# A graph layer with top-2 experts: the second expert bias added by VectorE from a spread table, and a node stage with prefetch

### Which function is being tuned?

```python
# graph layer, x normalised: n = 3125, H = 8 heads of C = 32
xs_j, xd_i = x_src[src], x_dst[dst]                     # edges, and one loop per node
alpha = leaky(sum(xs_j * att_src[etype]) + sum(xd_i * att_dst[etype]))
a = exp(alpha - segment_max(alpha, dst)[dst])
a = a / segment_sum(a, dst)[dst] * ew
out = segment_sum(xs_j * a, dst) + bias
h = layernorm(out + x) * ln1_g + ln1_b
x = x0 + layernorm(h + gelu(h @ ffn_W1.T + ffn_b1) @ ffn_W2.T + ffn_b2) * ln2_g + ln2_b
# expert layer, on layernorm(x) = xn
vals, idx = top_k(xn @ gate_w + gate_b, 2)
w = softmax(vals)
y_e = relu(xn @ w1[e] + b1[e]) @ w2[e] + b2[e]          # for the two experts of a node
x = x + layernorm(xn + sum(w * y_e)) * gamma + beta
```

### What does the change do?

The second expert bias: a table of the 16 bias rows is spread over all partitions (4096 floats each), VectorE adds the tile's row as it moves the product out of the bank, and TensorE's pick product with its preparation is gone. VectorE loads the tile's expert number into a register for it.

The node stage: weights, vectors and the first rows are loaded during the edge stage, and GpSimd adds the first bias to two groups there; VectorE makes the first group's self product; the order of the norms, square roots, gate turns and gate products at the end of the stage differs. Beta and gamma are loaded with the gate weights, beta is added behind the first eight gathers of the expert loop, and the gain of the last normalisation is applied block by block.

```diff
             def _(sp):
+                    if n == TURNED:
+                        sp.wait_ge(s_ready, 1)
+                        sp.dma_start(fw1, ...).then_inc(s_fw, 16)
+                        sp.dma_start(fw2, ...).then_inc(s_fw, 16)
+                        sp.dma_start(fb1, a["ffn_b1"]).then_inc(s_fw, 16)
+                        for i in range(6):
+                            sp.dma_start(vecs[:, i, :], ...).then_inc(s_vec, 16)
+                        rows_in(sp, 0, own_in[0], scratch["xs"]).then_inc(s_nin[0], 16)
+                sp.wait_ge(s_sum, (LOTS - RING // 2) * LOT)
+                for g in range(EARLY_GROUPS):
+                    rows_in(sp, g, xln[:, of_group(g), :], scratch["xln"]).then_inc(s_nin[g], 16)
             def _(g):                                  # edge stage, GpSimd, behind the gathers
+                g.wait_ge(s_vec, 16 * 6)
+                g.wait_ge(s_nin[0], 32)
+                g.wait_ge(s_nin[1], 16)
+                for i in range(EARLY_GROUPS):
+                    g.tensor_tensor(xln[:, of_group(i), :], xln[:, of_group(i), :], spread(vecs[:, 0, :], GROUP), ALU.add).then_inc(s_biased, 1)
...
                 p.wait_ge(s_self, 1)                   # node stage, GpSimd
-                own_part(0)
+                p.wait_ge(s_hs, 1)
                 for g in range(GROUPS):
                     if g + 1 < GROUPS:
                         own_part(g + 1)
...
+                        if g == GROUPS - 1 and f == 3: # node stage, ScalarE, among the Gelus
+                            root(GROUPS - 2, 1, s_var2, s_std2)
+                            root(GROUPS - 3, 2, s_var3, s_std3)
...
                         v.wait_ge(s_nin[0], 32)        # node stage, VectorE, first group
-                        v.wait_ge(s_vec, 16 * 6)
-                        link(v.tensor_tensor(xln[:, rows, :], xln[:, rows, :], spread(vecs[:, 0, :], GROUP), ALU.add))
-                        v.wait_ge(s_own, 1)
+                        v.wait_ge(s_biased, EARLY_GROUPS)
+                        link(v.tensor_tensor(got..., own_in[0]..., wself..., ALU.mult))
...
+                second_norm(GROUPS - 2)                # node stage, VectorE, end
+                third_norm(GROUPS - 3)
+                third_norm(GROUPS - 2)
+                residual(GROUPS - 1)
+                second_norm(GROUPS - 1)
+                third_norm(GROUPS - 1)
+                for c in range(GROUPS):
                     choose(c)
...
+                for g in range(GROUPS - 2):            # node stage, TensorE, end
+                    pe.wait_ge(s_gtc, 3 * (g + 1))
+                    gate_turn(g + 1)
+                    gate(g)
...
                         for j in range(WBUFS):         # expert stage, loads
                             first_weights(sp, 0, j)
+                        sp.dma_start(biases.rearrange("p e d -> p (e d)"), a["ebias"]....to_broadcast([P, EXPERTS * D])).then_inc(s_bias2, 16)
...
                 with v.Fori(0, TURNS) as i:            # expert loop, VectorE
                     for j in range(TURN):
+                        e, = numbers(nc, v, texp[0:1, bass.ds(i * TURN + j, 1)], EXPERTS - 1)
                         take(v, s_eofree)
                         take(v, s_ey)
-                        v.tensor_copy(eout[:, j % OUTS, :], banks[6 + j % 2][:, 0:D]).then_inc(s_eyc, 1)
-                        picked(i, j + 2)
+                        v.tensor_tensor(eout[:, j % OUTS, :].unsqueeze(1), banks[6 + j % 2][:, 0:D].unsqueeze(1),
+                                        biases[:, bass.ds(e, 1), :], ALU.add).then_inc(s_evicted, 1)
+                        take(v, s_evicted)
+                        v.sem_inc(s_eyc, 1)
+                        v.sem_inc(s_eyfree, 1)
...
-                    take(pe, s_epick)                  # expert loop, TensorE
-                    pe.matmul(prod, epick[:, j % PICKS, :], bparts[:, :], start=True, stop=False)
                     take(pe, s_er, KE)
+                    take(pe, s_eyfree)
...
-                sp.dma_start(gamma, ...).then_inc(s_gamma, 16)   # combine, behind the row loads
...
-                s.wait_ge(s_gamma, 32)                 # combine, ScalarE
+                s.wait_ge(s_eps, 1)
...
-                        gp.tensor_tensor(yn[:, rows, :], yn[:, rows, :], spread(gamma, GROUP), ALU.mult).then_inc(s_gain9, 1)
+                    for b in range(g * GROUP, (g + 1) * GROUP):
+                        gp.wait_ge(s_nr9, b + 1)
+                        gp.tensor_tensor(yn[:, b, :], yn[:, b, :], gamma, ALU.mult).then_inc(s_gain9, 1)
```

More of the change, by code:

```diff
@@ L55 @@
 TILES_AHEAD = TILES + 2
-PARTS = 3
-QUAD = 32
 GROUP = 5
@@ L501, in build @@
         dlane = at(o, LOTS)[0:H]; o += LOTS
+        early_at = o
         tkey = at(o, LOTS, P); o += LOTS * P
@@ L505, in build, with spread, of_group, rows_in @@
         assert o <= WIDE_AT, o
+        o = early_at
+        fw1 = at(o, KD, F); o += KD * F
+        fw2 = at(o, KF, D); o += KF * D
+        vecs = at(o, 6, D); o += 6 * D
+        fb1 = at(o, KF); o += KF
+        own_in = [at(o, GROUP, ROW)]; o += GROUP * ROW
+        assert o <= ARENA, o
+        xln = at(2 * BLOCKS * D, BLOCKS, D)
+        EARLY_GROUPS = 2
+        assert (2 * BLOCKS + EARLY_GROUPS * GROUP) * D <= RING * LOT * SUMS
+        s_nin = [sem(f"node_rows_loaded{g}") for g in range(GROUPS)]
+        s_fw = sem("ffn_weights_loaded")
+        s_vec = sem("row_vectors_loaded")
+        s_biased = sem("first_group_biased")
+        def spread(vec, n=BLOCKS):
+            return vec.unsqueeze(1).to_broadcast([P, n, D])
+        def of_group(g):
+            return slice(g * GROUP, (g + 1) * GROUP)
+        def rows_in(sp, g, buf, src):
+            return sp.dma_start(buf, src.rearrange("(t p) d -> p t d", p=P)[:, of_group(g), :])
         def heads_of(r, s0, s1):
@@ L861, in build @@
         gturn = at(o - KF * GT, 2, KD * GROUP, P)
-        h1in = at(o, 2, GROUP, ROW); o += 2 * GROUP * ROW
+        own_in.append(at(o, GROUP, ROW)); o += GROUP * ROW
+        assert o <= acc_at, o
+        o = acc_at + BLOCKS * SUMS
         logits = at(o, BLOCKS, EXPERTS); o += BLOCKS * EXPERTS
-        assert o <= ARENA
+        assert o <= early_at
         top = kind[:, 0:BLOCKS * 8].rearrange("p (b n) -> p b n", n=8)
@@ L869, in build @@
         gb = neglocal[:, KD * EXPERTS:(KD + 1) * EXPERTS]
+        gamma = neglocal[:, (KD + 1) * EXPERTS:(KD + 1) * EXPERTS + D]
         beta = src_at[:, 0:D].bitcast(fp32)
         DOWN_BANKS = 3
-        s_nin = [sem(f"node_rows_loaded{g}") for g in range(GROUPS)]
         s_x0in = sem("x_rows_loaded")
-        s_fw = sem("ffn_weights_loaded")
-        s_vec = sem("row_vectors_loaded")
         s_self = sem("self_weights_ready")
@@ L914, in _ @@
             def _(sp):
[L915 to L920, removed]
+                for g in range(1, GROUPS):
                     if g >= 2:
                         sp.wait_ge(s_own, g - 1)
[L923 to L928, removed]
+                    rows_in(sp, g, own_in[g % 2], scratch["xs"]).then_inc(s_nin[g], 16)
+                    if g == 1:
+                        sp.dma_start(x1, a["x"].rearrange("(t p) d -> p t d", p=P)).then_inc(s_x0in, 16)
+                    if g >= EARLY_GROUPS:
+                        rows_in(sp, g, xln[:, of_group(g), :], scratch["xln"]).then_inc(s_nin[g], 16)
                 sp.dma_start(gw, a["gate_w"].rearrange("(k p) n -> p k n", p=P)).then_inc(s_gw, 16)
@@ L931, in _ @@
                 sp.dma_start(beta, a["evecs"][1:2, :].to_broadcast([P, D])).then_inc(s_gw, 16)
+                sp.dma_start(gamma, a["evecs"][0:1, :].to_broadcast([P, D])).then_inc(s_gw, 16)
                 for g in range(GROUPS):
@@ L946, in own_part @@
                     own = h1[:, rows, :].rearrange("p t (h c) -> p (t h) c", c=C)
-                    loaded = h1in[:, g % 2, :, :].rearrange("p t (h c) -> p (t h) c", c=C + 2)[:, :, 0:C]
+                    loaded = own_in[g % 2].rearrange("p t (h c) -> p (t h) c", c=C + 2)[:, :, 0:C]
                     self_weights = wself[:, rows, :].rearrange("p t h -> p (t h)").unsqueeze(2).to_broadcast([P, GROUP * H, C])
[L949 to L952, removed]
+                    if g >= EARLY_GROUPS:
+                        link.also(p.tensor_tensor(xln[:, rows, :], xln[:, rows, :], spread(vecs[:, 0, :], GROUP), ALU.add))
                     link(p.tensor_tensor(own, loaded, self_weights, ALU.mult))
@@ L970, in _ @@
                         p.wait_ge(s_x0in, 16)
[L971 to L976, removed]
+                    p.tensor_tensor(x1[:, of_group(g), :], x1[:, of_group(g), :], spread(vecs[:, 4, :], GROUP), ALU.add).then_inc(s_shift, 1)
                 link.close()
@@ L996, in turned_copies, with gate_copies @@
                                      ACT.Copy).then_inc(s_ftc, 1)
+                def gate_copies(g):
+                    for q in range(3):
+                        s.wait_ge(s_gt, 3 * g + q + 1)
```

(132 more changed lines are left out.)

69 lines of the change are left out of this document (11 added, 58 removed).

### Where does the old version spend its time?

One profiled execution on the slowest core, in us unless ns is written; L12 is line 12 of the kernel. 1 busy time (PEld: TensorE's weight loads), 2 busy tenths in 40 slices (PEclk: granted clock), 3 DMA queues, 4 the chain that ended last, 5 costly groups with the idle time before them and its releaser, 6 DMA issues. The chain is left out here.

```text
span 1248.0 us, 18090 instructions
## 1 busy us (share of the span) xinstructions
PE 993.0 (80%) x4932; PEld 803.7 (64%) x4933; DVE 754.5 (60%) x1974; ACT 551.0 (44%) x1338; POOL 654.8 (52%) x621
## 2 busy tenths in 40 slices
PE   4946778878787887868707999998549999999873
PEld 3725566656566665656505777777429999999763
DVE  7455888888787888878879545747761111111127
ACT  1477666657566566664003233431114333333313
POOL 4177777777777777777028430100344555555205
PEclk9966887878787788878757999997559999999987
DMA  5655545555555555454083100000486666676363
GB/s 171 210 191 146 177 147 179 147 177 150 175 176 149 164 160 180 146 179 111 3 248 124 49 0 0 21 22 22 147 264 184 209 204 211 202 204 202 106 210 103
DMA packets 94133, 183.16 MB, mean 147 GB/s; under 512 B 13083, under 2 KB 56426, under 8 KB 90730
## 3 DMA queue, kind: packets, MB, share of 16 engines
q1 hardware_dynamic: 66426, 105.70, 26.0%
q0 software_dynamic: 26624, 75.80, 21.3%
q10 hardware_dynamic: 1008, 0.79, 0.3%
HBM read 160.35 MB, written 21.89 MB: 146 GB/s over the span
## 5 line engine op out<-in xcount | busy, mean ns | idle before, releaser
L554 POOL DMA_INDIRECT arena<-xs_t,src_at x416 | 400.5, 963 | 153.1 <-issue 117.0
L794 PE MATMUL bank<-arena 128*128 128x273 f32 x832 | 300.5, 515 | 28.0 <-issue 26.4
L794 PEld LDWEIGHTS bank<-arena 128*128 128x128 f32 x832 | 195.5, 249 | 80.2 <-issue 30.6
L593 DVE TENSOR_TENSOR arena<-arena,bank 128x273 f32 x416 | 181.4, 436 | 70.7 <-PE bank L794 49.1
L707 ACT ACTIVATE arena<-lane,neglocal 128x128 f32<-128x128 f32 x416 | 131.8, 387 | 109.8 <-PE bank L794 109.7
L1569 DVE COPY arena<-bank 128x256 f32<-128x256 f32 x64 | 27.2, 424 | 218.6 <-DVEq L75 218.6
L1684 PE MATMUL bank<-arena 128*128 128x128 f32 x1024 | 126.6, 277 | 0.0
L1434 POOL DMA_INDIRECT y_t<-arena,row_out x64 | 63.1, 986 | 112.9 <-POOLq L75 103.1
L1684 PEld LDWEIGHTS bank<-arena 128*128 128x128 f32 x1024 | 121.3, 194 | 0.1
L1700 PE MATMUL bank<-arena 128*128 x512 | 121.2, 379 | 0.0
L678 DVE TENSOR_TENSOR arena<-arena,bank 128x1024 f32<-128x1024 f32 x104 | 120.0, 1217 | 0.9
(11 more groups left out here) (286 smaller groups left out, 1336.5 us busy)
## 6 DMA issues: line engine op xcount, KB each, us to landing
arena<-in_ew SPq DMA_DIRECT2D x80, 512.0 KB, 8.5
arena<-slots_t SPq DMA_DIRECT2D x26, 1024.0 KB, 5.5
arena<-xs_t,src_at POOLq DMA_INDIRECT x416, 2.9
arena<-y_t SPq DMA_DIRECT2D x6, 640.0 KB, 9.4
xs_t<-arena SPq DMA_DIRECT2D x5, 680.0 KB, 3.6
arena<-xs_t SPq DMA_DIRECT2D x5, 680.0 KB, 6.9
arena<-in_x SPq DMA_DIRECT2D x5, 640.0 KB, 7.5
xln_t<-arena SPq DMA_DIRECT2D x5, 640.0 KB, 5.2
```

Of the source, the lines that this page charges most:

```text
L554: g.indirect_dma_start(out=xg[:, n % RING, s, 0:ROW], out_offset=None, in_=scratch["xs"], in_offset=bass.IndirectOffsetOnAxis(ap=src_at[:, ...
L593: v.tensor_tensor(sums, sums, banks[2 + j % SUM_BANKS][:, 0:SUMS].unsqueeze(1), ALU.add).then_inc(s_add, 1)
L794: pe.matmul(banks[2 + j % SUM_BANKS][:, 0:SUMS], hot[:, n % HOTS, s, :], xg[:, n % RING, s, :], start=True, stop=True).then_inc(s_sum, 1)
```

### What were the times without the change?

| what | before |
|---|---|
| time, median of 3 | 1245.69 us |
| the profiled execution, its span | 1249.79 us, 1248.0 us |
| mean granted clock of TensorE | 0.848 |
| TensorE products | 993.0 us busy (80%) |
| VectorE | 754.5 us (60%) |
| ScalarE | 551.0 us (44%) |
| GpSimd | 654.8 us (52%) |
| end of the edge stage, in the timeline | 628 us |
| node stage and gate | 628 to 891 us |
| routing and first loads | 892 to 938 us |
| expert loop | 938 to 1183 us |
| combine | 1184 to 1248 us |

### What did the forecast say?

The prediction took three places, each bound by something else (VectorE at the node stage's entry, saturated TensorE in the expert loop, gamma's load in the combine); -15 + 4 - 4 + 3 - 7 + 4 - 11 = -26 us gave 1219 us, between 1206 and 1233.

### What happened to the run time?

Run time went down by 2.9%.

The changed kernel takes 1208.49 us (median of 4 runs, 1204.05 to 1217.16) against 1245.65 us before: a ratio of 0.9708, 95% interval 0.9651 to 0.9765. The profiled execution was the slowest of the four, 1217.16 us with a span of 1215.1 us. A second set of runs of the same kernel gave 1211.1 us (1206.15 to 1216.0) and a ratio of 0.9718 (0.9676 to 0.9761). The runs spread over 13 us, those of the kernel before over 4.3 us in its first four; the spread has to be explained too, and a part that is worth a few us is read from stage times and not from medians.

The account below looks back on a forecast made before the run.

Parts of the forecast that it names:

- Entry of the node stage: Before TensorE's first work there: prefetching removes VectorE's wait and add, GpSimd starts behind the normalisation; about 15 us won.
- The split: Node stage entry: wait and add removed, GpSimd started behind the normalisation; about 8.5 + 2.7 + 4 = 15 us.
- Early bias adds inside the edge stage: Last lots of the edge stage, where VectorE sets the pace: GpSimd's bias adds for two groups cost 4 us.
- End of the node stage: Turning a group ahead and less work behind the last residual win 4 us; square roots among last Gelus cost 3.
- Expert loop: TensorE is saturated; dropping the pick product saves 0.11 us of a tile, 7 us over 64 tiles.
- The 2 MB table: Start of the expert loop: the bias table joins the loads there and costs 4 us.
- Combine: First deviations waited 12 us for gamma, last in the load queue; loading it early wins about 11 us.
- The feared turn: Expert loop: VectorE's eviction outlasts TensorE's tile, 64 tiles lose half a microsecond each, ending near 1252 us; slower overall: 0.04.

Follow-up runs that it names:

- the second profile: Profile of the changed kernel run again with no edit, span 1205.5 us; that set of runs measured 1211.1 us.

### Why was the prediction right, and where its sum was short?

The forecast was 1219 us, between 1206 and 1233, a gain of about 26 us; the kernel takes 1208.49 us, a gain of 37. The direction held. The range held by 2.5 us, and one of the four runs, 1204.05 us, lies under it. The main cause of the measured gain is not the bias that the change is named for but what stands around it: in the profile whose span fell from 1248.0 to 1215.1 us, the entry of the node stage (from the end of the edge stage to TensorE's first turn) gave 15.1 us, the combine 9.5 and the gate (from the first turn for the gate products to the last logits) 9.4, while the swap of the bias gave 6.8 us in the loop and lost 5.2 at its start. That profile beat the forecast by 6.9 us: 5.7 at the end of the node stage and 3.7 in the edge stage, less 2.5 in the rest. With the pick product put back on TensorE and all else left as changed, the kernel took 1210.87 us, against 1211.1 us for the changed kernel beside it: no difference.

- **Entry of the node stage, forecast 15 us.** Measured 15.1 (33.5 to 18.4 us). The split held as well: with the prefetch alone undone the entry grew by 8.2 us, which leaves 6.9 for GpSimd beginning behind VectorE's normalisation. The rows agree: a tiny VectorE operation that took 2.89 us beside GpSimd takes 0.17 us without it, and the first half of the normalisation 2.07 in place of 6.27.
- **Early bias adds inside the edge stage, forecast 4 us lost.** Measured 3.4 us in the last lot: with the loads and these adds put back into the node stage it took 19.6 us in place of 23.0. VectorE's operations with both inputs in the on-chip memory SBUF were stretched from 0.29 and 0.28 us to 1.32 and 2.19 beside GpSimd's two adds, and ended 0.15 us behind the end of one add each; its add with one input in a bank took 0.43 us there as elsewhere. The Trainium skill, page "SBUF — State Buffer", section "SBUF: two separate sides", says that a VectorE instruction with two inputs of that memory and a GpSimd instruction that reads it exclude one another for a whole instruction; the trace agrees, with these durations. The edge stage as a whole ended at 628.5 us all the same, against 628.2 before, and at 625.1 us with the prefetch undone: in the profile before one lot had waited 4.00 us for a gather. So the forecast loss is not seen in the whole. Whether the kernel before waits like this in each execution is open; it left one profile.
- **End of the node stage, forecast 4 us won by the order and 3 lost to the square roots among the Gelus, 1 us net.** This is the term that was mis-sized. With the order of the three engines put back, the time from the first turn to the last logits was 224.9 us; with the changed order it was 221.4 us in one profile and 211.8 in another, so the term measured 3.5 and 13.1 us. (Against the kernel before, 228.1 us, the gain is 6.7 and 16.3; 3.2 us of it are not the order's.) The gate alone fell from 38.6 us to 29.3 or 22.2. Before, TensorE waited 2.89 us for the copies of its turn ahead of the first gate products, and now it does not. I counted only the serial steps that overlap, and not that more of the gate can also be done before TensorE's clock falls: 20 gate products take 4.29 us at the low level and 2.30 at the high one. Before, the clock's mean over the gate was 0.55 in the profile; after, 0.58 in one and 0.79 in the other. The square roots cost 2.2 us where the clock stayed high and 4.7 where it fell around them (feed-forward 189.6 and 192.1 us, against 187.4 without them).
- **Expert loop, forecast 7 us won.** Measured 6.8 (240.3 to 233.5 us), 0.11 us a tile: the distance between starts, not the 0.28 us shown for the pick product, was the right price. TensorE was the limit and stayed it.
- **The 2 MB table, forecast 4 us lost.** Measured 5.2 against before. With one row loaded in place of the table, the first move out of a bank came 7.9 us earlier, so the bytes themselves cost 7.9 us: a wait of 5.65 us for the second weights that stand behind the table in the queue, and products at the low clock behind this wait. With the pick product put back the gain there was only 5.2, so the swap saves 2.7 us at this place apart from its table: the issue of GpSimd's second gather takes 3.97 us, and with the pick product it took 7.81.
- **Combine, forecast 11 us won.** Measured 9.5: 7.6 are gamma's early load, shown in the stage by putting that load back behind the rows, and 2.0 remain with it put back. The gain applied block by block may be their cause; it was not undone alone, and the combine of the changed kernel and of the runs that left gamma early lies between 52.2 and 53.8 us.
- **The feared turn, VectorE's move out of the bank longer than TensorE's tile.** It did not come near: VectorE's add takes 0.42 us, and VectorE idles 3.31 us of a tile's 3.74.

```profile
931.36 0.42 DVE L1571 TENSOR_TENSOR arena<-bank,arena 128x256 f32<-128x256 f32 x1 [3.30 <-DVEq L73]
935.10 0.42 DVE L1571 TENSOR_TENSOR arena<-bank,arena 128x256 f32<-128x256 f32 x1 [3.31 <-DVEq L73]
```

What stays open is why the clock falls early in some executions of the changed kernel and late in others. In the first profile it was also low around the square roots (0.83 over 10 us, 1.00 in the second profile), and so it was, with a gate of 29.3 us, in the profile with the pick product put back; but without the prefetch it was 0.83 there too, and the gate still took only 21.1 us. In the three profiles of the new order in which it stayed high around the square roots (the second one, the one with gamma put back and the one with one row of the table), the gate took 22.2, 22.0 and 21.9 us. That the gate's clock makes the spread of all the runs is shown for the two profiled executions, 9.6 us apart, of which 7.1 are in the gate and 2.5 in the feed-forward part, and fits the order put back, where the runs agree within 2.6 us. The other runs left no trace, and the mean clock of a whole execution does not tell: it was 0.856 in the run of 1217.16 us and in that of 1207.5 us.

### What carries over to other kernels?

Price a change by stage before reading its name: the engine that is saturated in the loop gave 6.8 us, while two waits for small loads and one engine in the way of another gave 25 (15.1 at the entry of the node stage and 9.5 in the combine). A table spread over 128 partitions is paid in the bytes written, 2 MB from 16 KB here, and those bytes stood in front of the next loads in the queue: 7.9 us. Before pricing a stretch of TensorE's work, look at its granted clock, and in more than one profile.

### What did the runs show of the hardware that was not expected?

TensorE's clock fell while the engine was almost always busy: in the first profile of the changed kernel it was at full speed (2.4 GHz) from behind the square roots to the end of the feed-forward products, and in the gate, with turns and products of 16 columns and no pause of the products longer than 0.80 us, it was at the low level (1.2 GHz) from about 844 us on, 5 us into the gate; in the second profile the same work kept the high level to about 851 us, 14 us into it. One window of each, the same 6 us of the two timelines:

```profile
845.00:851.00 6.00, 6.00 (x30) 6.00 (x30) 5.31 (x20) 1.68 (x4) 0.00 (x0) 0.50 0.02 4
```

```profile
845.00:851.00 6.00, 5.21 (x49) 5.14 (x48) 5.16 (x30) 2.18 (x6) 0.00 (x0) 1.00 0.10 35
```

The Trainium skill, page "TensorE: Matmul & The Clock Gate", section "HAM oscillation — how this bites in real kernels", puts the falls of the clock in its kernel down to the engine's waits for transfers; here no transfer ends a wait of TensorE in this stretch, and the pauses are short.

An operation of VectorE on 128x5 elements took 2.89 us beside a GpSimd add of 128x1280 in the entry of the kernel before, as long as that add itself (2.88 us), against 0.17 us in the changed kernel, where GpSimd was idle.
